# A graph attention layer: exponential taken straight from the scores, then one minimum-times-adjacency pass; the residual's +0.5 on GpSimd

### Which function is being tuned?

```python
# x: 2048 x 256, adj: 2048 x 2048 of zeros and ones (symmetric, about 1.6% ones)
attn_a = sigmoid(concat([adj @ x, x], 1) @ Wa.T + ba)      # one gate per node
attn_b = sigmoid(concat([adj @ x, x], 1) @ Wb.T + bb)
h = x @ W_sa
scores = (h @ a_left)[:, None] + (h @ a_right)[None, :]    # 2048 x 2048
e = where(adj != 0, exp(-leaky_relu(scores, 0.01)), 0.0)
attn = e / (e.sum(1, keepdims=True) + 1e-5)
x_a = attn @ h
x_b = adj @ (x @ W_gcnb) + b_gcnb
out = layernorm(x + sigmoid(attn_a * x_a + attn_b * x_b))
```

### Which lines change?

Before, VectorE made a tile of 0 or 1e30 from four adjacency tiles, took the maximum of scores and that tile, and ScalarE's exponential brought the blocked places to zero. Now ScalarE takes the exponential from the left scores with the right score in the bias, and VectorE takes the minimum with a value per neighbour (`cap`) and multiplies by the adjacency in one instruction. In VectorE's pair the low part now stands ahead of the masks. The +0.5 on the rows of x moves from four ScalarE passes in block 0 to four GpSimd passes behind the adjacency loads.

```diff
-EXP_AT = (7, 10)
+EXP_AT = (5, 8)
+MASK_AT = (6, 9)
...
 # GpSimd
             for n in range(NB * NG - 3, NB * NG):
                 landed(n)
+            pool.wait_ge(rows_loaded, 16)
+            for g in range(NB):
+                rows = slice(g * IT, (g + 1) * IT)
+                nc.gpsimd.tensor_scalar(x_r[:, rows, :], x_r[:, rows, :], 0.5, None, ALU.add).then_inc(half_added, 1)
...
 # ScalarE
-            def exp_f(p, h, jt):
-                act.wait_ge(relu_done, 2 * p + h + 1)
-                nc.scalar.activation(f_32[:, jt % SF, :], f_32[:, jt % SF, :], ACT.Exp,
-                                     bias=expo_f[:, jt:jt + 1], scale=-(1.0 - LEAK)).then_inc(f32_done, 1)
+            def exp_f(b, jt):
+                nc.scalar.activation(f_32[:, jt % SF, :], sl_wide[:, bass.ds(b * IB, IB)], ACT.Exp,
+                                     bias=expo_b[:, jt:jt + 1], scale=-(1.0 - LEAK)).then_inc(exp_done, 1)
...
+                    nc.scalar.activation(cap[:], expo_c[:], ACT.Exp).then_inc(cap_done, 1)
+                    act.wait_ge(sl_copied, NB)
...
             for p in range(PRE, JT // 2):
-                pair(p, 2 * p)
-                if p < IT + PRE:
-
-                    g = p - PRE
-                    act.wait_ge(rows_loaded, 16)
-                    nc.scalar.activation(x_r[:, g * IT:(g + 1) * IT, :], x_r[:, g * IT:(g + 1) * IT, :],
-                                         ACT.Copy, bias=0.5).then_inc(half_added, 1)
+                pair(p, 0, 2 * p)
...
 # VectorE
-            def missing(b, g):
-                dve.wait_ge(adj_ready, b * NG + g + 1)
-                nc.vector.tensor_scalar(miss[:, g % 2, :], adj[:, bass.ds((b * NG + g) * GJ * IB, GJ * IB)],
-                                        0.0, BIG, ALU.is_equal, ALU.mult).then_inc(miss_set, 1)
-
-            def masked_relu(n, b, jt):
-                dve.wait_ge(miss_set, b * NG + jt // GJ + 1)
-
+            def masked_f(n, b, jt):
+                dve.wait_ge(exp_done, n + 1)
                 nc.vector.scalar_tensor_tensor(
-                    out=f_32[:, jt % SF, :], in0=sl_wide[:, bass.ds(b * IB, IB)], scalar=s6[:, jt, 5:6],
-                    in1=miss[:, (jt // GJ) % 2, (jt % GJ) * IB:(jt % GJ + 1) * IB],
-                    op0=ALU.add, op1=ALU.max).then_inc(relu_done, 1)
+                    out=f_32[:, jt % SF, :], in0=f_32[:, jt % SF, :], scalar=cap[:, jt:jt + 1],
+                    in1=adj[:, bass.ds((b * JT + jt) * IB, IB)],
+                    op0=ALU.min, op1=ALU.mult).then_inc(f32_done, 1)
...
             def pair(p, b, jt):
 
-                relus(p, b, jt)
                 if not isinstance(p, int) or p >= PRE + 2:
                     low_part(p - 2, (jt - 4) % JT)
+                masks(p, b, jt)
...
             for p in range(PRE, JT // 2):
                 pair(p, 0, 2 * p)
...
-            dve.wait_ge(half_added, IT)
-            dve.wait_ge(sl_copied, NB)
+            dve.wait_ge(half_added, NB)
 
             def block_steps(b):
```

More of the change, by code:

```diff
@@ L48 @@
 S6_AFTER = 3
-RELU_AT = (5, 8)
-EXP_AT = (7, 10)
+EXP_AT = (5, 8)
+MASK_AT = (6, 9)
 CAST_AT = (8, 11)
 LOW_AT = (10, 13)
-PRE = len(RELU_AT)
+PRE = len(EXP_AT)
 TAIL = 7
@@ L58 @@
 RDOWN = 2.0 ** -21
-BIG = 1e30
 TINY = 1e-30
@@ L106, in graph_layer @@
         shift = sb("shift", [P, 1], F32)
-        expo_f = sb("expo_f", [P, JT], F32)
+        expo_b = sb("expo_b", [P, JT], F32)
+        expo_c = sb("expo_c", [P, JT], F32)
+        cap = sb("cap", [P, JT], F32)
         expo_q = sb("expo_q", [P, 1], F32)
@@ L117, in graph_layer @@
         adj = sb("adj", [P, NB * JT * IB], F16)
-        miss = sb("miss", [P, 2, GJ * IB], BF16)
         f_32 = sb("f_32", [P, SF, IB], F32)
@@ L190, in graph_layer @@
         r_cols = sem("r_cols")
-        miss_set = sem("miss_set")
-        relu_done = sem("relu_done")
+        cap_done = sem("cap_done")
+        exp_done = sem("exp_done")
         f32_done = sem("f32_done")
@@ L329, in cast_f, with pair @@
                   .then_inc(fh_done, 1)
-            def pair(p, jt):
-                exp_f(p, 0, jt)
-                exp_f(p, 1, jt + 1)
+            def pair(p, b, jt):
+                exp_f(b, jt)
+                exp_f(b, jt + 1)
                 if not isinstance(p, int) or p > PRE:
@@ L375, in _ @@
                     nc.scalar.activation(q[:], s6[:, :, 4], ACT.Exp, bias=expo_q[:], scale=-LEAK).then_inc(q_done, 1)
+                    nc.scalar.activation(cap[:], expo_c[:], ACT.Exp).then_inc(cap_done, 1)
+                    act.wait_ge(sl_copied, NB)
                 if t in EXP_AT:
-                    exp_f(EXP_AT.index(t), 0, 2 * EXP_AT.index(t))
-                    exp_f(EXP_AT.index(t), 1, 2 * EXP_AT.index(t) + 1)
+                    exp_f(0, 2 * EXP_AT.index(t))
+                    exp_f(0, 2 * EXP_AT.index(t) + 1)
                 if t in CAST_AT:
@@ L421, in block_steps @@
                 for h in range(JT // 2):
-                    pair(b * (JT // 2) + h, 2 * h)
+                    pair(b * (JT // 2) + h, b, 2 * h)
                     if h == 2:
@@ L494, in low_part, with masks @@
                                         f_hi[:, jt % ST:jt % ST + 2, :], ALU.subtract).then_inc(fl_done, 1)
-            def relus(p, b, jt):
+            def masks(p, b, jt):
                 if jt % GJ == 0:
-                    missing(b, jt // GJ)
-                masked_relu(2 * p, b, jt)
-                masked_relu(2 * p + 1, b, jt + 1)
+                    dve.wait_ge(adj_ready, b * NG + jt // GJ + 1)
+                masked_f(2 * p, b, jt)
+                masked_f(2 * p + 1, b, jt + 1)
             def pair(p, b, jt):
-                relus(p, b, jt)
                 if not isinstance(p, int) or p >= PRE + 2:
                     low_part(p - 2, (jt - 4) % JT)
+                masks(p, b, jt)
             def x_low(c):
@@ L594, in exponents @@
                 nc.vector.tensor_scalar(expo_q[:], shift[:], -FSHIFT, None, ALU.add)
-                nc.vector.tensor_scalar(expo_f[:], nsr[:], shift[:], FSHIFT, ALU.subtract, ALU.add)\
+                nc.vector.tensor_scalar(expo_c[:], nsr[:], shift[:], FSHIFT, ALU.subtract, ALU.add)
+                nc.vector.tensor_scalar(expo_b[:], s6[:, :, 5], -1.0, None, ALU.mult).then_inc(dve_step, 1)
+                chain[0] += 1
+                dve.wait_ge(dve_step, chain[0])
+                nc.vector.tensor_scalar(expo_b[:], expo_b[:], shift[:], FSHIFT, ALU.subtract, ALU.add)\
                   .then_inc(expo_set, 1)
@@ L608, in _ @@
                     exponents()
-                if t in RELU_AT:
-                    relus(RELU_AT.index(t), 0, 2 * RELU_AT.index(t))
+                if t == S6_AFTER + 2:
+                    dve.wait_ge(cap_done, 1)
+                if t in MASK_AT:
+                    masks(MASK_AT.index(t), 0, 2 * MASK_AT.index(t))
                 if t in LOW_AT:
```

### Where does the old version spend its time?

The page is one execution under the profiler, slowest core; times in us unless marked ns, Lnnn a source line. Parts: engine busy times, 40 slices in busy tenths (PEclk is TensorE's granted clock), DMA queues, the critical chain, the costliest instruction groups (busy, mean ns, idle before and its releaser), DMA issues.

```text
span 189.5 us, 4092 instructions
## 1 busy us (share of the span) xinstructions
PE 174.4 (92%) x1464; PEld 140.8 (74%) x1464; DVE 154.7 (82%) x315; ACT 122.1 (64%) x209; POOL 17.8 (9%) x31
## 2 busy tenths in 40 slices
PE   1695999999899999999999999999999999999960
PEld 1441464468678888888888888888888888888850
DVE  0389999989288995499999939999996699987783
ACT  2135937942799881969459756981983879377231
POOL 0004014211221000000030000003000000030121
PEclk9999999999999999999999999999999999999995
DMA  4972908999999960000002000000020000002011
GB/s 117 237 284 33 189 3 161 214 344 301 214 214 213 216 129 0 0 0 0 0 2 111 0 0 0 0 0 0 24 86 0 3 2 0 3 0 111 3 55 57
DMA packets 5692, 15.76 MB, mean 83 GB/s; under 512 B 1200, under 2 KB 1840, under 8 KB 5552
## 3 DMA queue, kind: packets, MB, share of 16 engines
q0 software_dynamic: 2304, 8.39, 22.5%
q1 hardware_dynamic: 3376, 7.22, 11.0%
HBM read 21.90 MB, written 2.10 MB: 127 GB/s over the span
## 4 chain that ended last, share of the span: by engine, by line
PE 66%; DMA 18%; issue 5%; DVE 5%; ACT 2%; SPq 2%; POOL 1%; POOLq 0%
PE gcn L849 13%; PE gcn L851 13%; PE att L865 13%; PE att L859 13%; PE att L861 13%; DMA x_r<-in_xrows 7%; DMA adj<-in_adjT 6%; DMA w_f<-in_w 4%; SPq L257 1%; DVE f_lo L493 1%; DVE peaks_w L539 1%; ACT f L321 1%; DVE peaks_x L521 1%; ACT x_r L387 1%; DVE x_t L651 1%
## 5 line engine op out<-in xcount | busy, mean ns | idle before, releaser
L859 PE MATMUL att<-r_hi,f_hi 128*128 128x257 f16 x256 | 61.8, 273 | 0.9 <-ACT f_hi L328 0.9
L861 PE MATMUL att<-r_lo,f_hi 128*128 128x256 f16 x256 | 61.7, 272 | 0.0
L849 PE MATMUL gcn<-r_hi,adj 128*128 128x258 f16 x256 | 60.7, 273 | 0.0
L851 PE MATMUL gcn<-r_lo,adj 128*128 128x258 f16 x256 | 60.5, 272 | 0.0
L321 ACT ACTIVATE f<-f,expo_f 128x512 f32<-128x512 f32 x64 | 43.4, 717 | 24.0 <-DVE f L484 23.9
L484 DVE SCALAR_TENSOR_TENSOR f<-sl_wide,s,miss 128x512 f32<-128x512 f32 (+1 forms) x64 | 45.1, 746 | 0.9
L865 PE MATMUL att<-r_hi,f_lo 128*128 128x257 f16 x256 | 45.4, 273 | 0.2 <-DVE f_lo L493 0.2
L493 DVE TENSOR_TENSOR f_lo<-f,f_hi 128x1024 f16<-128x1024 f32 x32 | 38.9, 1219 | 5.5 <-ACT f_hi L328 5.2
L328 ACT CAST f_hi<-f 128x1024 f16<-128x1024 f32 x32 | 32.9, 1030 | 0.0
L859 PEld LDWEIGHTS att<-r_hi,f_hi 128*128 128x128 f16 x256 | 24.9, 97 | 4.4 <-ACT f_hi L328 1.2
L865 PEld LDWEIGHTS att<-r_hi,f_lo 128*128 128x128 f16 x256 | 24.8, 97 | 3.7 <-DVE f_lo L493 0.5
(11 more groups left out here) (106 smaller groups left out, 157.4 us busy)
## 6 DMA issues: line engine op xcount, KB each, us to landing
adj<-in_adjT POOLq DMA_DIRECT2D x16, 512.0 KB, 9.3
x_t<-in_xT SPq DMA_DIRECT2D x4, 512.0 KB, 7.5
x_r<-in_xrows SPq DMA_DIRECT2D x1, 2048.0 KB, 13.0
out_dram<-x_r SPq DMA_DIRECT2D x3, 512.0 KB, 2.6
w_f<-in_w SPq DMA_DIRECT2D x1, 512.0 KB, 8.5
out_dram<-x_r SPq DMA_DIRECT2D x4, 128.0 KB, 1.8
wsat<-in_w_saT SPq DMA_DIRECT2D x1, 256.0 KB, 2.6
bg<-in_b_row SPq DMA_DIRECT2D x1, 128.0 KB, 6.9
```

The costliest lines, as they stand in the source:

```text
L849: nc.tensor.matmul(gcn[it][:, 0:GC], a, r_hi[:, jt, G0:RC], start=(jt == 0), stop=False, skip_group_check=True)
L851: return nc.tensor.matmul(gcn[it][:, 0:GC], a, r_lo[:, jt, G0:RC], start=False, stop=(jt == JT - 1), skip_group_check=True)
L859: nc.tensor.matmul(att[it][:, 0:HC], f, r_hi[:, jt, 0:HC], start=(jt == 0), stop=False, skip_group_check=True)
L861: nc.tensor.matmul(att[it][:, 0:D], f, r_lo[:, jt, 0:D], start=False, stop=False, skip_group_check=True)
```

### How long did it take before?

| What | us |
|---|---|
| time, median of 3 runs (191.19 to 192.34) | 192.22 |
| span of the profiled execution | 189.5 |
| TensorE products busy (92%) | 174.4 |
| VectorE busy (82%) | 154.7 |
| ScalarE busy (64%) | 122.1 |
| GpSimd busy (9%) | 17.8 |

### What did the forecast say?

The prediction took TensorE to bound the stretch, at 2.20 us a unit. From 192.2 us it took 1.6 for unit 4 and added 7.7 for one stall at unit 12: 198.3 us, range 195.5 to 202.5.

### Did it help?

| What | before | after |
|---|---|---|
| time, median of 4 runs each, us | 191.7 (191.07 to 192.34) | 214.1 (212.79 to 215.9) |
| span of the profiled execution, us | 189.5 | 212.8 |
| TensorE products busy, us | 174.4 | 177.8 |
| VectorE busy, us | 154.7 | 144.1 |
| ScalarE busy, us | 122.1 | 118.0 |

A forecast was written before the change was run, and what follows sets the result against it.

The forecast's parts named there:

- Where the loss arises: At unit 12 of block 0, TensorE stands still once for the low part behind VectorE's wait: 7.7 us.
- How long: At unit 12: low part wanted at 69.1, VectorE's wait over at 75.6, low part done at 76.8; 7.7 us idle.
- The size of a pass: GpSimd's four +0.5 passes of 128x1024 behind the adjacency loads: estimated 1.6 us each, 6.4 us together.
- When the loads land: End of the adjacency loads, read from the DMA share falling from 1.00 to 0.26 at 69 us: near 69.2.
- The gain at unit 4: Block 0, unit 4: moving the +0.5 off ScalarE gives back about 1.6 us of TensorE's time.
- The hole itself: TensorE's one gap, at unit 4: ScalarE's exponentials wait for residual rows (48.33) and its 1.06 us +0.5 pass; about 1.6 us.
- The new exponential and mask: Mask passes and dropped ScalarE passes are off the path elsewhere: TensorE waits for neither engine after 53 us.
- The strongest way to the other side: Before block 1: adjacency transfers freed, passes end before VectorE arrives, only the gain stays, 190.6 us; chance of faster 0.07.

### Why the prediction had the direction and missed the size

Main cause: the four +0.5 passes over the rows of x moved to GpSimd behind the last adjacency load, while VectorE's wait for them stayed ahead of block 1. So it stood ahead of the low part (`f_lo`) that units 12 and 13 of block 0 need; a unit is TensorE's 20 products on one tile of 128 neighbours, 2.20 us. TensorE stood still for 21.0 us and lost 2.2 us more behind that, nearly all of it to a granted clock of half its rate. With VectorE's wait alone moved to the residual, which is the first to read these rows, the kernel took 191.15 us in place of 214.1, and the kernel before 190.51 beside it; with the move made alone on the kernel before, it took 216.58 us.

- **Where the loss arises: right.** The prediction said that TensorE would stand once, at unit 12, for the low part behind VectorE's wait. It did, and behind the start nowhere else.
- **How long: wrong, 21.0 us against 7.7.** The prediction had the wait over at 75.6; it was over at 90.0. The difference of 14.4 us has three parts: 7.0 before the first pass, 4.6 in the passes, 2.75 in the landing of the loads. The failing step is the first: the prediction let the passes begin as the last load lands, and put nothing between the two. GpSimd took 7.0 us between the last load and its first pass. With a small GpSimd addition laid among the loads (it ran at 55.18), the first pass followed the last load, at 74.42, by 0.15 us, so this is a charge that is paid once. The Trainium skill, "GPSIMD Engine Reference", section 2.1, names such a charge: the first call of freshly loaded code waits for that code, about 6 us, with no instruction in the profile. The trace agrees, with 6.8 us from the second configuration instruction (72.2) to the first pass (79.0). The kernel before had the same pair of instructions at 71.0, with the first power at 96.1; a charge paid there was hidden.
- **The size of a pass: wrong.** 1.6 us was estimated, 2.757 us measured, so 11.0 us for the four and 4.6 more than predicted. The prediction leaned the right way from ScalarE's 1.06 us, but not far enough. Its sentence from the Trainium skill, "GPSIMD Engine Reference", section 3.1, gave an estimate of 1.54 us from a best case of 1.8 cycles per element. The pass measured here took 1.8 times that, and the measurement decides.
- **When the loads land: 2.75 us off.** The prediction took 69.2 from the fall of the DMA share; the last load landed at 71.95. About 0.9 of it is that everything, the first product too, began later in the profiled execution (41.8 against 40.9). TensorE also wanted the low part later than predicted, at 70.66 and not 69.1, which gives 1.6 us back. But some 1.5 us of the 2.75 was a misreading of the profile before: the last of the 16 load semaphores reached GpSimd there at 70.7, though the DMA share had fallen to 0.26 in the window from 69 us.

```profile
L284 POOLq EVENT_SEMAPHORE  x16: 17/17/17, 21.4 to 70.7; - x16
```

- **The clock: left out.** The sum let TensorE go on at its old rate after the stretch. The granted clock had fallen to 0.50 (1.2 GHz), and one unit's worth of products took 4.39 us in place of 2.20, 4.22 of it counted from start to start.
- **The gain at unit 4: right for the move, half lost to the new exponential and mask.** The prediction took the +0.5 on ScalarE to cost 1.6 us at unit 4. With the move alone, TensorE came to the low part of unit 12 28.3 us after its first product, in place of 29.7: 1.4 us back, near enough. In the changed kernel it took 28.9 us, and 0.8 us came back, as TensorE there waits 0.4 us for `r_lo` (the low part of the products x W) at the first products of block 0, with 0.6 us between the two arrivals. The prediction gave the new exponential and mask no such cost. The hole itself seems to depend also on when the rows of x land, which was not tried by itself. With the +0.5 back on ScalarE and the new mask, ScalarE's first pass over them began 6.3 us after the first product, in place of 7.4, and there was no hole; in the median of the runs nothing of it shows, 190.76 us against 190.51.
- **The new exponential and mask: right that they are off the path elsewhere.** VectorE's busy time fell by 10.6 us, the mask tiles, and one pass takes 746 ns as the maximum did; TensorE bounds the blocks, so the time did not move.
- **The strongest way to the other side** needed loads and passes to be over before VectorE arrives. VectorE arrived at about 56.8 (its last mask pass of block 0 began at 55.40 and two take 1.40) and then sat idle for 33.5 us.

So 7.7 idle less 1.6 stood in the forecast, and 21.0 idle plus 2.2 clock less about 0.8 came: 22.4 us.

### What carries over to other kernels?

When work moves to another engine, look for the wait on it, and put that at the first instruction that reads the result: here a wait for four GpSimd passes, put ahead of a block instead of at its reader, cost 22 us, and at its reader nothing measurable. Before GpSimd is given a first elementwise pass behind reductions and loads, read in the trace where its configuration instructions stand and how long its next instruction takes to come; the 7 us before the first pass are free only where nobody waits. Read the end of a load from the semaphore that reports it and not from the fall of the DMA share: here they lay 1.5 us apart. Add to every long stall of TensorE what the granted clock costs behind it.

### What did the runs show that was not expected?

- From GpSimd's second configuration instruction to its first elementwise operation it took 6.8 us with the transfers over, and 10.2 us (45.0 to 55.18) with a small addition laid in the middle of the adjacency loads. GpSimd issued no load meanwhile, and the DMA share fell to 0.08 in the window from 55 to 56 us. Why it took longer there was not tried.
- Where GpSimd's four passes ran beside VectorE (the kernel with VectorE's wait at the residual), both slowed, and unevenly: the mask pass went from 746 to 1524 ns at most and a 128x4 addition from 0.17 to 0.99 us, while the 128x1024 subtraction kept its 1.22 us in the same stretch. GpSimd's passes took 3.0 us in the median and 3.78 at most, in place of 2.76.
